# All three passes of row tile 0 and then of row tile 1 in each context product of a two-layer graph kernel

**Trace summary.** The page is one execution under the profiler, slowest core; times in us unless marked ns, Lnnn a source line. Parts: engine busy times, 40 slices in busy tenths (PEclk is TensorE's granted clock), DMA queues, the critical chain, the costliest instruction groups (busy, mean ns, idle before and its releaser), DMA issues.

```text
span 2016.8 us, 36197 instructions
## 1 busy us (share of the span) xinstructions
PE 1992.4 (99%) x12996; PEld 1973.2 (98%) x12996; DVE 1529.2 (76%) x4398; ACT 1082.1 (54%) x2373; POOL 203.7 (10%) x425
## 2 busy tenths in 40 slices
PE   8999999999999999999999999999999999999997
PEld 8999999999999999999999999999999999999997
DVE  7777777777777767777677776777867777677777
ACT  6554655546555464555645555455464644646455
POOL 0101010110101101010010100101001010010110
PEclk9999999999999999999999999999999999999999
DMA  6110110101101001010100101001010010101100
GB/s 220 48 56 17 33 40 17 56 17 33 40 17 56 25 24 40 17 55 25 39 26 16 56 25 48 18 17 56 23 48 25 25 48 17 48 24 33 40 1 16
DMA packets 62255, 74.68 MB, mean 37 GB/s; under 512 B 3840, under 2 KB 61824, under 8 KB 61952
## 3 DMA queue, kind: packets, MB, share of 16 engines
q1 hardware_dynamic: 62080, 72.37, 11.3%
HBM read 59.77 MB, written 12.58 MB: 36 GB/s over the span
## 4 chain that ended last, share of the span: by engine, by line
PE 96%; DVE 2%; ACT 1%; issue 0%; DMA 0%; POOL 0%; DVEq 0%; ACTq 0%; POOLq 0%
PE gemm_ps L508 48%; PE ctx_ps L644 17%; PE gemm_ps L557 13%; PE turn_ps L508 7%; PE gemm_ps L562 7%; PE turn_ps L626 3%; PE turn_ps L613 1%; DVE hT L867 1%; ACT hT L749 1%; DVE small L958 0%; DVE arena L1020 0%; DVE arena L995 0%; DVE arena L1009 0%; DMA x_in<-xT_dram 0%; DVE small L962 0%
## 5 line engine op out<-in xcount | busy, mean ns | idle before, releaser
L508 PE MATMUL gemm_ps<-w_hi,hT 128*128 128x384 f32 x3072 | 843.1, 339 | 0.0
L508 PEld LDWEIGHTS gemm_ps<-w_hi,hT 128*128 128x128 f32 x3072 | 561.9, 188 | 1.0
L508 PE MATMUL gemm_ps<-w_lo,hT 128*128 128x384 f32 x1536 | 519.2, 338 | 0.0
L1148 POOL TENSOR_TENSOR small<-small,exps 128x2 f32<-128x2 f32 x192 | 142.2, 740 | 1750.9 <-DVE small L1076 714.4
L644 PE MATMUL ctx_ps<-val,probsT 128*128 128x386 f32 x1344 | 311.0, 339 | 0.0
L508 PEld LDWEIGHTS gemm_ps<-w_lo,hT 128*128 128x128 f32 x1536 | 288.9, 188 | 0.0
L731 ACT CAST proj<-gemm_ps 128x512 fp32r<-128x512 f32 x192 | 112.6, 587 | 326.8 <-PE gemm_ps L562 326.6
L557 PE MATMUL gemm_ps<-hT,w_hi 128*128 128x256 f32 x1152 | 283.5, 283 | 4.3 <-DVE w_lo L849 4.3
L557 PE MATMUL gemm_ps<-hT,w_lo 128*128 128x256 f32 x1152 | 283.2, 282 | 0.0
L726 ACT COPY gemm_ps<-bias_rows 128x384 f32<-128x384 f32 x512 | 240.5, 487 | 23.1 <-DVE val L855 18.9
L644 PEld LDWEIGHTS ctx_ps<-val,probsT 128*128 128x128 f32 x1344 | 239.3, 189 | 1.7
(11 more groups left out here) (95 smaller groups left out, 2685.5 us busy)
## 6 DMA issues: line engine op xcount, KB each, us to landing
x_in<-x_dram SPq DMA_DIRECT2D x32, 384.0 KB, 3.1
out_dram<-arena SPq DMA_DIRECT2D x32, 384.0 KB, 2.4
arena<-xT_dram SPq DMA_DIRECT2D x30, 384.0 KB, 3.2
adj<-adj_dram SPq DMA_DIRECT2D x32, 256.0 KB, 2.7
adjT<-adjT_dram SPq DMA_DIRECT2D x32, 256.0 KB, 3.0
sym<-side_dram SPq DMA_DIRECT2D x32, 256.0 KB, 3.7
x_mid<-w_dram SPq DMA_DIRECT2D x28, 192.0 KB, 2.8
arena<-w_dram SPq DMA_DIRECT2D x8, 192.0 KB, 4.6
```

What stands on the lines that cost most here:

```text
L508: ins = nc.tensor.matmul(out, st, mv, start=(fresh and done == 0), stop=(done == len(first + last) - 1), skip_group_check=not fresh)
L1148: gp.tensor_tensor(dst, src, exponent, ALU.pow).then_inc(pow_done, 1)
```

**Starting point.**

- median of 3 runs: 2018.86 us (2018.47 to 2019.08)
- the profiled execution's own time: 2018.51 us
- its span in the trace: 2016.8 us
- TensorE matmul, busy: 1992.4 us (99%)
- VectorE, busy: 1529.2 us (76%)
- ScalarE, busy: 1082.1 us (54%)
- granted TensorE clock, mean: 0.998
- chain of waits: share on TensorE: 96%, of it 17% in the context matmuls (L644)
- context matmuls (L644): 1344 + 576, about 339 ns each, overlapping

**Reference program.**

```python
# layers 0 and 1
attention = delta_exp_u / (jnp.sum(delta_exp_u, axis=2, keepdims=True) + 1e-10)
ctx = jnp.matmul(attention, h_lin)
h = jax.nn.relu(_layer_norm(ctx, ln_a[l], ln_b[l]))
...
# layers 2 and 3
ctx = jnp.einsum('bij,bjd->bid', attn * upper, hl) + diag_a[..., None] * hs \
    + jnp.einsum('bij,bjd->bid', attn * lower, hr)
mean = ctx.mean(-1, keepdims=True)
```

**Patch.** The waits for the low values move up behind row 0's high pass, and row 1's high pass moves behind all of row 0. The matmuls, their operands and the adds within each row are the same.

```diff
@@ context, L653 to L672
                 for r in range(ROWS):
                     if n in (1, 2):
                         pe.wait_ge(z_ready[n - 1][r], i * 3 + 1)
                     else:
                         pe.wait_ge(ctx_free[r], i * 6 + max(n - 2, 0))
                     passes(r, 0, 0)
-                for r in range(ROWS):
-                    for kind in kinds:
-                        released(pe, i, (kind, l, s, r))
-                for r in range(ROWS):
+                    if r == 0:
+                        for row in range(ROWS):
+                            for kind in kinds:
+                                released(pe, i, (kind, l, s, row))
                     passes(r, 0, 1)
                     if r == 0:
                         if l < 2:
                             pe.wait_ge(probsT_ready, i * 4 + n + 1)
                         else:
                             pe.wait_ge(probs_lo[s], 2 * i + l - 1)
                     passes(r, 1, 0).then_inc(ctx_filled, 1)
```

**Forecast.** The prediction took TensorE, busy 99% of the span, to bound the kernel. Stalls of 1.04 to 1.23 us a pair, near 1.1, over 15 steady pairs made 16 us, or about 2035 us; it predicted 2034.5 us, range 2026 to 2040.

**Effect.** Slower: a run takes 0.75% more time than it did.

The changed kernel takes 2033.76 us (2033.38 to 2034.18, four runs) against 2018.78 us for the kernel before beside it: 15.0 us more, ratio 1.0075, 95% interval 1.006 to 1.009. The span in the trace grows from 2016.8 to 2032.2 us.

A forecast was written before the change was run, and what follows sets the result against it.

The forecast's parts named there:

- TensorE bounds the kernel, so there was no wait to win: Whole kernel, context products included: TensorE is busy 99% of the span and hardly waits; the change removes no matmul.
- Context/3/1: the fourth of its 18 loads waits in place of the seventh: In context/3/1 the fourth load goes at 1017.70 instead of 1017.13, 0.04 us of it paid before: 0.53 us lost.
- Context/1/0: 0.4 to 0.5 us a pair: In context/1/0 the third load, due at 1053.31, must wait for the low value ending at 1053.69: 0.4 to 0.5 us.
- Context/2/0: 0.1 to 0.2 us a pair: In context/2/0 the seventh load, not the tenth, now needs the low attention, which ends at 1083.00: 0.1 to 0.2 us.
- The other five products have their low parts earlier: The remaining five of a pair's eight context products have their low parts earlier, unlike the three short of cover.
- The sum: The three context stalls together: 1.04 to 1.23 us a pair, near 1.1; 16 us over 15 steady pairs.
- The stalls recur and aren't absorbed: Across the pairs: VectorE does the low parts late because it itself follows TensorE, so the stalls should recur, not be absorbed.
- The strongest other way: an earlier row 0 shortens the chain behind context/1/0: From context/1/0 through its statistics to the next turn: shorter chain, stalls taken up by slack, 2016 us; no separate chance given.

**Why the prediction was right, and which sizes missed.**

**The main cause.** The change lengthens the kernel from 2018.8 to 2033.8 us because TensorE's wait for the low values now stands behind row 0's high pass alone. The high pass of row 1 used to fill that time. The waits that come up short are in two of the eight context products of a pair, context/3/1 (7.3 us over the 16 pairs, from the start times of the weight loads) and context/1/0 (5.4 us), with 2.1 us in context/2/0. Moving only the waits, with the matmuls in the order of before, gave 2033.7 us; the total is so close by chance, as context/3/1 cost 8.7 us there and context/2/0 0.6. Making the two low values sooner on VectorE, with the changed order on TensorE, gave 2020.1 us where the kernel before took 2019.1.

**TensorE bounds the kernel, so there was no wait to win.** Right, but for a small rest. The waits view lists no wait in the context products before the change, and afterwards the time between first and last load of the context products grew by 15.35 us, where the span grew by 15.4. The rest: the first load behind the wait was already late in the kernel before, by 0.05 us a pair in context/3/1 and 0.13 in context/1/0. The same two low values made sooner, with the order of before on TensorE, gave 2018.0 us, 0.7 us less by the load starts.

**Context/3/1: the fourth of its 18 loads waits in place of the seventh, 0.53 us a pair.** The wait is right, and 0.52 us was measured, but two errors cancel in the size. Before, the last low value ended at 1017.59 of the trace, between the fourth load (1017.13) and the seventh (1017.70). The prediction took 0.04 us off the fourth load's 0.57 as paid before the change. It hadn't been paid: the load behind the late seventh followed after 0.13 us in place of 0.18, which gave the delay back in full. After the change the fourth load is 0.57 us late and the next follows after 0.11, which gives back 0.07, a gain that the prediction didn't have. It is lost in 14 pairs, not 15, because for the last two pairs VectorE's written order makes this value earlier; they show no stall.

**Context/1/0: 0.4 to 0.5 us a pair.** Too large; measured 0.36. The third of its twelve loads does come 0.48 us late, but before the change the fifth load was already 0.13 us late, where the prediction read it as on time. It had spread the twelve loads evenly over one merged row of 2.12 us: the second load follows the first after 0.12 us and not 0.18, and the row holds the 0.13. The load behind a late one gives 0.07 us back before and after, so that cancels. The cost is 0.48 less 0.13.

**Context/2/0: 0.1 to 0.2 us a pair.** Too large for a steady pair: the seventh load comes 0.15 us late, and the next one gives 0.07 back, so 0.07 stay. Over all pairs it is 2.14 us, or 0.13 a pair, because pairs 0, 12 and 15 lose 0.50, 0.28 and 0.47 us. In these the fourth load waits too, for a low value, which the prediction didn't foresee.

**The other five products have their low parts earlier.** Right, but for one pair: in pair 14 the fourth load of context/2/1 waits for a low value, and that product loses 0.39 us.

**The sum.** 1.04 to 1.23 us a pair was forecast (its terms give 1.03 at the low end); a steady pair loses 0.95 (0.52 + 0.36 + 0.07). The two terms that were too large are in part made good by the single stalls of pairs 0, 12, 14 and 15, and the total is 15.35 us by the load starts and 15.0 by the medians, beside the 16 of the forecast. That the total stands nearer than two of its three terms is luck.

**The stalls recur and aren't absorbed.** Right. The distance comes back in each pair: the cost of context/1/0 is within 0.02 us of 0.36 in pairs 1 to 15, and that of context/3/1 between 0.51 and 0.54 in pairs 0 to 13. The reason given, that VectorE does these low parts late because it follows TensorE, fits this, but no run tried it by itself.

**The strongest other way: an earlier row 0 shortens the chain behind context/1/0.** It didn't happen. VectorE does start row 0's statistics 0.36 us earlier, measured against the last load of context/1/0, but row 1's start 0.55 us after that load as before, in all of the pairs 1 to 14. In the trace it waits 0.42 us for row 1 between the two. With the stalls of contexts 3/1 and 1/0 taken away on VectorE, the new order on TensorE took 2020.1 us and the old one 2018.0. With these two products put back into the old order, the other six, in the new order, gained nothing: 2021.1 against 2019.1 us.

**What to carry to other kernels.**

Where one engine is busy 99% of the time, as TensorE here, a new order of the same work has next to nothing to win but a wait that it removes. Before such a change, note for each wait in the moved code when its producer ends and which instruction would stand behind the wait afterwards: where independent work stands between a product and the wait, that work is the cover. A wait that no row shows may have no cover left: here the loads behind two such waits were already 0.05 and 0.13 us late, inside merged rows. If the new order is wanted for another reason, move the producer: here an exchange of two items on VectorE and one item put between two others took 13.6 of 15.0 us back.

**What the runs showed of the hardware.**

The load behind a late one follows sooner than usual: 0.11 us after it, where a load of these products that stands behind a 386-column matmul otherwise follows by 0.18 us. This is so at all 49 loads of the changed kernel's context products that came over 0.07 us late, for example in context/3/1 (0.75 us, then 0.11), 1/0 (0.66, then 0.11) and 2/0 (0.33, then 0.11), so each of these stalls costs 0.07 us less than the delay of its load. A smaller delay is given back in full: in context/3/1 of the kernel before, 0.23 us and then 0.13.

From the end of VectorE's row to the start of the load that waited for it there were 0.12 us in context/3/1 of the changed kernel (1024.73 to 1024.85) and 0.06 us in context/1/0 (1061.36 to 1061.42; 0.054 unrounded), the same in every steady pair. The Trainium skill, page "Perfetto Trace Analysis", section "Summary: the profiler window per engine type", says that a VectorE row ends with the acknowledged write and that the signal's way to the other engine isn't in it; the gap agrees in its sign. In the kernel with only the waits moved it is 0.22 us in context/3/1 and unchanged in context/1/0, though both have one more wait ahead of the load. The same 0.22 us stands in context/2/0 of pairs 0, 12 and 15 of the changed kernel. What makes it 0.22 stays open.
